# Node MLP of a graph network: the second bias as two one-row matmuls on TensorE instead of an add on GpSimd

**Trace summary.** The page is one execution under the profiler, slowest core; times in us unless marked ns, Lnnn a source line. Parts: engine busy times, 40 slices in busy tenths (PEclk is TensorE's granted clock), DMA queues, the critical chain, the costliest instruction groups (busy, mean ns, idle before and its releaser), DMA issues. The chain is left out here.

```text
span 2393.7 us, 38512 instructions
## 1 busy us (share of the span) xinstructions
PE 2072.8 (87%) x10309; PEld 1684.4 (70%) x10309; DVE 1657.8 (69%) x4601; ACT 1123.9 (47%) x2262; POOL 1217.3 (51%) x929
## 2 busy tenths in 40 slices
PE   5869996739999998959999996995779998869998
PEld 4747774627777777748888875885667776658876
DVE  5937775647888888646555556776788886647877
ACT  1546665725556565431111101234777776734444
POOL 1537536475667777322222202666344443658886
PEclk9979998968999999979999997998989999989999
DMA  1023327986888889453222214776799997989998
GB/s 36 10 89 113 104 83 188 230 176 149 196 199 210 212 204 221 101 208 110 87 87 88 83 49 111 180 170 177 257 257 295 294 293 213 312 229 322 322 319 242
DMA packets 235913, 432.44 MB, mean 181 GB/s; under 512 B 40601, under 2 KB 43018, under 8 KB 235554
## 3 DMA queue, kind: packets, MB, share of 16 engines
q0 software_dynamic: 80064, 165.05, 34.3%
q1 hardware_dynamic: 155746, 266.16, 31.6%
HBM read 266.33 MB, written 167.22 MB: 181 GB/s over the span
## 5 line engine op out<-in xcount | busy, mean ns | idle before, releaser
L1496 POOL DMA_INDIRECT n_v<-x_sums,n_idx x79 | 127.5, 1614 | 180.6 <-DVE n_idx L1575 173.0
L740 ACT ACTIVATE el_xT_hi<-el_psT 128x512 fp32r<-128x512 f32 x80 | 43.5, 596 | 306.6 <-PE el_psT L723 306.6
L686 POOL DMA_INDIRECT el_xs<-x,el_idx x40 | 40.8, 1020 | 286.9 <-DVE el_idx L752 283.8
L1241 POOL DMA_INDIRECT nm_u<-x_sums,nm_idx x79 | 123.7, 1566 | 116.8 <-issue 61.7
L1229 POOL DMA_INDIRECT nm_x<-messages,nm_idx x79 | 129.6, 1641 | 86.0 <-DMA nm_x<-in_x_dram 68.0
L1671 POOL DMA_INDIRECT n_v<-conv_sums,n_idx x79 | 123.5, 1563 | 55.9 <-DMA n_v<-conv_hidden 30.2
L1676 POOL TENSOR_TENSOR n_x<-n_x,n_b_row 128x512 f32<-128x512 f32 x79 | 138.7, 1770 | 0.0
L1283 PE MATMUL nm_ps<-w_hi,nm_hT_hi 128*128 128x512 f32 x316 | 130.4, 413 | 8.3 <-DVE nm_hT_lo L1389 8.2
L990 POOL DMA_INDIRECT ea_sums<-x,src_row x40 | 71.6, 1789 | 125.8 <-DVE ea_sums L1038 125.8
L1283 PE MATMUL nm_ps<-w_lo,nm_hT_hi 128*128 128x512 f32 x316 | 127.1, 402 | 0.0
L1283 PE MATMUL nm_ps<-w_hi,nm_hT_lo 128*128 128x512 f32 x316 | 126.8, 401 | 0.0
(11 more groups left out here) (361 smaller groups left out, 6738.6 us busy)
## 6 DMA issues: line engine op xcount, KB each, us to landing
x_sums<-e_sums SPq DMA_DIRECT2D x80, 256.0 KB, 4.5
nm_x<-in_x_dram SPq DMA_DIRECT2D x78, 256.0 KB, 3.5
x<-nm_y SPq DMA_DIRECT2D x78, 256.0 KB, 6.9
x_attended<-nm_y SPq DMA_DIRECT2D x78, 256.0 KB, 7.5
n_x<-x_attended SPq DMA_DIRECT2D x78, 256.0 KB, 4.7
x<-n_x SPq DMA_DIRECT2D x78, 256.0 KB, 4.3
conv_hidden<-n_gz SPq DMA_DIRECT2D x78, 256.0 KB, 4.5
n_v<-conv_hidden SPq DMA_DIRECT2D x78, 256.0 KB, 7.5
```

The costliest lines, as they stand in the source:

```text
L1241: nc.gpsimd.indirect_dma_start(u[r][:, :], None, comp_b, bass.IndirectOffsetOnAxis(idx[:, 1, h, r:r + 1], 0), bounds_check=last_sum, compu ...
L1496: nc.gpsimd.indirect_dma_start(v[s][:, :], None, comp_b, bass.IndirectOffsetOnAxis(idx[:, s:s + 1], 0), bounds_check=last_sum, compute_op= ...
```

**Timings so far.**

- time, median of 3 runs: 2383.34 us (2381.76 to 2399.6)
- the profiled execution: 2395.62 us, span 2393.7 us
- busy share of the span: PE 87%, PEld 70%, DVE 69%, ACT 47%, POOL 51%
- the stage from 500 to 1045 us, busy: PE 492.10, DVE 420.42, ACT 288.02, POOL 337.37 us
- of it 700 to 800 us, busy: PE 95.59, DVE 83.32, ACT 58.40, POOL 71.17 us, granted clock 1.00
- GpSimd's bias add, L1235, x79: 109.5 us, 1811 ns mean
- VectorE's copy to u, L1410: 549 ns median of all; 1129 ns mean from 700 to 806 us

**Computes.**

```python
def _L1_gnn_ref(h, edge_index, W1, b1, W2, b2):
    send, rec = (edge_index[0], edge_index[1])
    agg = jax.ops.segment_sum(h[send], rec, num_segments=h.shape[0])
    x = h + agg
    x = jax.nn.relu(x @ W1 + b1)
    x = x @ W2 + b2
    return x
...
x = _layernorm(x + _L0_gnn_ref(...), axis=-1)
x = _layernorm(x + _L1_gnn_ref(x, edge_index, L1_gnn_W1, L1_gnn_b1, L1_gnn_W2, L1_gnn_b2), axis=-1)
```

**Modification.** The second bias is no longer spread over 128 partitions and added to x1 by GpSimd. It is loaded as one row, split into a high part and a remainder on ScalarE and VectorE once, and added in PSUM: two more matmuls per tile at the end of `down`, with a row of ones as the stationary operand. VectorE's `finish` waits for x1 itself instead of the biased x1.

```diff
--- before.py
+++ after.py
@@ -1145,7 +1145,9 @@
         uT_hi, uT_lo = ([sb(f"{n}{h}", [P, KC, D], F32R) for h in range(2)] for n in ("uT_hi", "uT_lo"))
         hT = [sb(f"hT{m}", [P, D]) for m in range(KC)]
         hT_hi, hT_lo = sb("hT_hi", [P, KC, D], F32R), sb("hT_lo", [P, KC, D], F32R)
-        b1_col, b2_row = sb("b1_col", [P, KC]), sb("b2_row", [P, D])
+        b1_col, b2_row = sb("b1_col", [P, KC]), sb("b2_row", [1, D])
+        ones, b2_parts = sb("ones", [1, P], F32R), [sb(f"b2_{n}", [1, D], F32R) for n in ("high", "low")]
+        b2_high, b2_low = sem("b2_high"), sem("b2_low")
         idx = sb("idx", [P, 2, 2, G4], I32)
         st, mv = [sb(f"st{w}", [P, G4, 6]) for w in range(2)], [sb(f"mv{w}", [P, G4, 2]) for w in range(2)]
         std, rstd, shift = ([sb(f"{n}{w}", [P, G4]) for w in range(2)] for n in ("std", "rstd", "shift"))
@@ -1159,8 +1161,8 @@
             "measured", "var_ready", "std_ready", "inverted", "coef_ready"))
         y_added, y_measured, y_var_ready, y_std_ready, y_inverted, y_coef_ready = (sem(n) for n in (
             "y_added", "y_measured", "y_var_ready", "y_std_ready", "y_inverted", "y_coef_ready"))
-        x1_ready, u_ready, x1_biased, turned, high, low = (sem(n) for n in (
-            "x1_ready", "u_ready", "x1_biased", "turned", "high", "low"))
+        x1_ready, u_ready, turned, high, low = (sem(n) for n in (
+            "x1_ready", "u_ready", "turned", "high", "low"))
         h_done, h_ready, h_high, h_low, y_done, y_ready = (sem(n) for n in (
             "h_done", "h_ready", "h_high", "h_low", "y_done", "y_ready"))
         reloaded, ids_ready = sem("reloaded"), sem("ids_ready")
@@ -1195,7 +1197,7 @@
         def _(sp):
             with nc.allow_non_contiguous_dma(reason="a bias onto the partitions, once"):
                 sp.dma_start(b1_col[:, :], b1.rearrange("(m p) -> p m", p=P)).then_inc(bias_in, 16)
-            sp.dma_start(b2_row[:, :], bias_rows(b2)).then_inc(bias_in, 16)
+            sp.dma_start(b2_row[:, :], b2.rearrange("(a n) -> a n", a=1)).then_inc(bias_in, 16)
             sp.dma_start(g.rec[0][:, :, :], g.rec_dram[0].rearrange("(t p) c -> p t c", p=P)).then_inc(reloaded, 16)
 
             def load(i, h, r):
@@ -1220,7 +1222,6 @@
         @block.gpsimd
         def _(pool):
             last_sum = pool.to_reg(TROWS - 1)
-            pool.wait_ge(bias_in, 32)
 
             def add_a(i, h, r):
                 if r == 0:
@@ -1230,10 +1231,6 @@
                                              bass.IndirectOffsetOnAxis(idx[:, 0, h, r:r + 1], 0),
                                              bounds_check=last_sum, compute_op=ALU.add).then_inc(got_a[h][r], 16)
 
-            def add_bias(i, h, r):
-                pool.wait_ge(x1_ready, (i * 2 + h) * G4 + r + 1)
-                nc.gpsimd.tensor_tensor(x1[h][r][:, :], x1[h][r][:, :], b2_row[:, :], ALU.add).then_inc(x1_biased, 1)
-
             def add_c(i, h, r):
                 if r == 0:
                     pool.wait_ge(c_ready, i * 2 + h + 1)
@@ -1242,7 +1239,7 @@
                                              bass.IndirectOffsetOnAxis(idx[:, 1, h, r:r + 1], 0),
                                              bounds_check=last_sum, compute_op=ALU.add).then_inc(got_c[h][r], 16)
 
-            skewed(pool, NG, [(-3, each(add_a)), (-1, each(add_bias)), (-2, each(add_c))], 2, ahead=3)
+            skewed(pool, NG, [(-3, each(add_a)), (-2, each(add_c))], 2, ahead=3)
 
         @block.tensor
         def _(pe):
@@ -1275,14 +1272,18 @@
                 t = q * G4 + r
                 if not (isinstance(t, int) and t < 2):
                     pe.wait_ge(y_added, t - 1)
+                if isinstance(t, int) and t == 0:
+                    pe.wait_ge(b2_low, 1)
                 n = 0
                 for k in range(KC):
                     if r == 0:
                         pe.wait_ge(h_low, q * KC + k + 1)
                     for ht, wt in ((hT_hi, w2_hi), (hT_hi, w2_lo), (hT_lo, w2_hi)):
-                        last = nc.tensor.matmul(ps2[r % 2][:, :], ht[:, k, r * P:(r + 1) * P], wt[:, k, :],
-                                                start=n == 0, stop=n == 3 * KC - 1)
+                        nc.tensor.matmul(ps2[r % 2][:, :], ht[:, k, r * P:(r + 1) * P], wt[:, k, :],
+                                         start=n == 0, stop=False)
                         n += 1
+                for part in b2_parts:
+                    last = nc.tensor.matmul(ps2[r % 2][:, :], ones[:, :], part[:, :], start=False, stop=part is b2_parts[1])
                 last.then_inc(y_done, 1)
 
             stages = [(0, chunk(0, up))]
@@ -1293,6 +1294,8 @@
         @block.scalar
         def _(act):
             act.wait_ge(bias_in, 32)
+            nc.scalar.activation(ones[:, :], g.ones[0:1, :], ACT.Copy)
+            nc.scalar.activation(b2_parts[0][:, :], b2_row[:, :], ACT.Copy).then_inc(b2_high, 1)
 
             def hidden(i, h, m):
                 q = i * 2 + h
@@ -1393,7 +1396,7 @@
                 q = i * 2 + h
                 t = q * G4 + r
                 dve.wait_ge(y_done, t + 1)
-                dve.wait_ge(x1_biased, t + 1)
+                dve.wait_ge(x1_ready, t + 1)
                 if past(q, 1):
                     dve.wait_ge(y_ready, t - G4 + 1)
                 nc.vector.tensor_tensor(ypre[r][:, :], ps2[r % 2][:, :], x1[h][r][:, :], ALU.add).then_inc(y_added, 1)
@@ -1409,6 +1412,10 @@
                     dve.wait_ge(turned, q * G4 + r - G4 + 1)
                 nc.vector.tensor_scalar(u[r][:, :], xb[h][r][:, :], rstd[0][:, r:r + 1], shift[0][:, r:r + 1],
                                         ALU.mult, ALU.add).then_inc(u_ready, 1)
+
+            dve.wait_ge(b2_high, 1)
+            nc.vector.tensor_tensor(b2_parts[1][:, :], b2_row[:, :], b2_parts[0][:, :].bitcast(F32), ALU.subtract)\
+              .then_inc(b2_low, 1)
 
             x_coefs = coefs(0, std_ready, inverted, coef_ready)
             y_coefs = coefs(1, y_std_ready, y_inverted, y_coef_ready)
```

**Effect.** Change in run time: +0.89%.

The kernel takes 2413.52 us (median, 2409.8 to 2417.54) where the kernel before, timed beside it, takes 2395.42 us (2380.14 to 2429.78): 1.0089 times, 95% interval 1.0072 to 1.0106. That is slower by 18 to 21 us. The profiled execution has a span of 2411.7 us, 18.0 us more than the one before.

A forecast was written before the change was run, and what follows sets the result against it. The prediction took TensorE to set the stage's pace: 36 us of added matmuls minus 16 us of gaps gave +20 us, likeliest 2403 us, range 2387 to 2420.

The forecast's parts named there:

- 36 us for the two matmuls per tile: On TensorE: two added 512-column matmuls in each of 79 tiles, 158 x 0.23 = 36 us more.
- 16 us of relief on VectorE: Before each group's last transpose: most of TensorE's 1 us wait for VectorE vanishes, about 16 groups, 16 us back.
- nothing by itself: On GpSimd: removing its adds, 109.5 us in the stage, returns nothing by itself, as no VectorE wait for them is recorded.
- the longer phase of TensorE: In the second product: with TensorE at 3.2 us per tile against VectorE's 2.51, VectorE catches up within the phase.
- VectorE's delay: VectorE reaches the second product's last tile at 765.22, TensorE finished at 763.80; carried to the buffer-freeing subtraction at 776.60.
- the held copy: On VectorE: u's copy may lose its stretch, 1129 ns mean against 549 ns median, once GpSimd's adds are gone.
- up to 22 + 15 us: TensorE's gaps at the start and in the longest waits go too, as gathers and VectorE run ahead without GpSimd's adds.
- the other side: Strongest way to the other side: gathers and VectorE run far ahead, gaps go, and the time ends at about 2382 us.

**Why the number came out right, and two of its terms did not.**

The forecast was 2403 us, 20 us above the 2383.34 us that was known of the kernel before; measured are 2413.52 against 2395.42 us, +18. The sum was right by luck: two errors cancelled. It set 36 us for the two matmuls per tile against 16 us of relief on VectorE; the runs show 68 against 52. (Both are differences of the stage's length, from its first product to the first transpose of the stage behind it. They hold in this order, adds taken off first and matmuls put in then: with the adds kept, the matmuls made the stage 101.9 us longer.)

**What the matmuls cost: 36 us forecast, 68 us measured.** The step was 158 matmuls x 0.23 us, "if a one-row operand streams like a full one and its weight load hides like the others". It does not. With the bias left out altogether the stage takes 494.2 us, with the one-row matmuls 562.2, a difference of 68.0 us. The two matmuls and the two steps around them start 0.32 to 0.34 us apart and not 0.23, which makes 0.87 us per tile. With the same pair on 128 rows (ones in the first row of the stationary operand, zeros in the others) every start is 0.23 us apart and the pair costs 38.2 us: there the forecast term was nearly right. The trace shows where the forecast's condition failed: at the switch to one row and at the switch back, the weight load starts together with its matmul, after 0.35 us of idling, while on 128 rows it starts a matmul ahead. Why it is not ahead there was not tested, nor whether it accounts for all four longer distances; that they hang on the one-row operand is shown. The Trainium skill's page "TensorE: Matmul & The Clock Gate", section "Why this matters for your kernels", says that a single matmul with 32 rows takes the time of one with 128. The length of the second one-row matmul agrees with that (0.39 us, like its neighbours); the first takes 0.49 us, and the distances do not agree: 0.32 to 0.34 us from start to start and not 0.23. Here the measurement decides.

**What taking the adds away gives: nothing by itself was the forecast, 52 us is the measurement.** The prediction reasoned that no wait of VectorE for GpSimd is recorded, so that GpSimd is off the path. With both the adds and the bias matmuls gone, the stage falls from 545.9 to 494.2 us and the kernel to 0.9776 times. The cost of the adds stood in the trace all the same, as length and not as waiting: VectorE's own instructions were longer while GpSimd added. In the kernel before, VectorE and GpSimd at 754 to 761 us (start us, length us, engine, line, operation):

```profile
755.88 0.69 DVE L1399 TENSOR_TENSOR nm_ypre<-nm_ps,nm_x 128x512 f32<-128x512 f32 x1
756.61 0.69 DVE L1401 BATCH_NORM_STATS2 nm_st<-nm_ypre 128x6 f32<-128x512 f32 x1
...
757.58 2.71 DVE L1410 TENSOR_SCALAR nm_u<-nm_x,nm_rstd,nm_shift 128x512 f32<-128x512 f32 x1
```

```profile
754.44 5.55 POOL L1235 TENSOR_TENSOR nm_x<-nm_x,nm_b_row 128x512 f32<-128x512 f32 x4
```

The four adds run from 754.44 to 759.99 us. VectorE's copy to u, which takes 0.55 us elsewhere, takes 2.71 and ends at 760.29, just behind the last add. The sum that reads PSUM (755.88) and the statistics with one operand (756.61) keep their 0.69 us in the same stretch. So it is not all of VectorE that is held, but the copy and, where they meet, the subtraction of two SBUF operands that makes the low part of the hidden values (hT_lo). In the kernel before 13 single copies take 1.66 to 3.06 us, and five subtractions 5.42 to 6.25 us in place of 0.69; each copy ends 0.30 us and each subtraction 0.56 us behind the last of four adds. With the bias matmuls in place and, on GpSimd, fills that read nothing instead of the adds, GpSimd was at least as busy, but no hT_lo took over 0.76 us and the kernel took 1.0117 times the time of before, beside 1.0502 with the adds. So for the subtraction it is the adds' reading that holds it; the copy was held by fills too, up to 1.20 us, and what it suffers from was not taken apart. The Trainium skill's page "SBUF — State Buffer", section "SBUF: two separate sides", states this as a rule: VectorE and GpSimd share a pair of ports, one holds it for its whole instruction and the other is blocked, and a VectorE operation with two SBUF inputs meets only a GpSimd operation that reads SBUF. The trace agrees on the last point: a subtraction took up to 6.69 us under adds, and 0.69 us in each of the eleven that met fills.

**Why the gaps closed: the longer phase of TensorE was named, the missing adds were the cause.** The prediction let VectorE catch up because TensorE would take 3.2 us per tile of the second product with two more matmuls, and said that VectorE's delay is carried to the subtraction that frees the transposes' PSUM buffer. With the bias matmuls in place and the adds put back, TensorE's phase was as long as in the changed kernel, and the time rose to 2514.08 us. With neither adds nor bias matmuls the phase was short, and the gap before the last transpose was 0.18 to 0.32 us all the same, against 1.07 us. That the delay reaches this subtraction fits the runs, as its wait goes with the adds; what made the delay was the held copy, of which the prediction spoke only as something that "may" be lost as well.

**The gaps were sized too small.** The 16 us stood for about 1 us in each of 16 groups. By the run with neither adds nor bias matmuls the relief has three parts: 11.1 us at the stage's start (11.6 in the changed kernel), where in the kernel before four adds had held the copies to u (four in 5.77 us) and four more an hT_lo (5.71 us at 532.02 us); 27.3 us of TensorE's idle time in the rest of the stage (31.1 to 3.8 us); and 13.3 us of its busy time there, at a mean granted clock of 1.00 and not 0.97. The kernel before shows the low clock behind a wait for a held hT_lo (a matmul that waited, then a stretch with its length, busy us of PE, PEld, DVE, ACT and POOL, granted clock, DMA share, GB/s):

```profile
572.44 0.79 PE L1283 MATMUL nm_ps<-w_hi,nm_hT_hi 128*128 128x512 f32 x1 [4.26 <-DVE nm_hT_lo L1389]
```

```profile
572.00:578.00 6.00, 5.56 (x13) 4.40 (x14) 4.87 (x13) 0.59 (x2) 0.00 (x0) 0.50 0.10 36
```

Not all of the start goes back to the adds' reading: with the fills it took 21.5 us, between the 16.3 of the changed kernel and the 27.9 of before, so GpSimd's time on its list, or the fills' milder hold of the copies, has a part in it. The prediction named the first two, up to 22 + 15 us, in the way the time could end on the other side; they came true, 38 us together, and the dearer matmuls covered them.

The main cause of the 18 us, then: 68 us of added TensorE time on an engine that sets the pace, of which 30 us is the one-row form, against 52 us given back because GpSimd's adds no longer hold VectorE. That it is the holding and not GpSimd's time was tested with the bias matmuls in place: there the stage took 647.8 us with adds, 567.0 with fills and 562.2 with neither.

**What to carry to other kernels.**

An engine that nobody is recorded as waiting for can still be on the path: compare the mean length of the other engine's instructions with their median (here 1129 against 549 ns for the copy) and look at the longest (6.25 us for a subtraction of 0.69), and lay the long ones beside what GpSimd does at that moment. A small constant added by a matmul is cheaper here as a full-height operand padded with zeros than as one row: 0.48 against 0.86 us per tile. Where a forecast is the difference of two large terms, test each term by leaving out one side; a sum that comes out right says little about either.

**What was not expected of the hardware.**

- One-row matmuls start 0.32 to 0.34 us from their neighbours on either side, full ones 0.23 us, with the same 512 columns; four distances per pair are longer. The weight load at either switch starts with its matmul and not one matmul ahead.
- Four GpSimd adds in a row held one VectorE subtraction for 6.66 us, until the last add was done, and not for one add's length only. Fills that only write left such subtractions at 0.69 us in eleven meetings.
- After a 4.66 us wait TensorE's granted clock was 0.50 for at least the stretch from 780 to 786 us, and its matmuls were 0.43 us apart.
